# Combining the routed rows on TensorE in a two-layer gated attention and mixture-of-experts kernel

**Trace summary.** One profiled execution on the slowest core, in us unless ns is written; L12 is line 12 of the kernel. 1 busy time (PEld: TensorE's weight loads), 2 busy tenths in 40 slices (PEclk: granted clock), 3 DMA queues, 4 the chain that ended last, 5 costly groups with the idle time before them and its releaser, 6 DMA issues.

```text
span 338.3 us, 5264 instructions
## 1 busy us (share of the span) xinstructions
PE 271.1 (80%) x1553; PEld 189.6 (56%) x1553; DVE 190.2 (56%) x498; ACT 121.4 (36%) x339; POOL 93.2 (28%) x123
## 2 busy tenths in 40 slices
PE   0105378989999999989885999997899799999850
PEld 0004255757777777767653566765555466666630
DVE  2999884933333333323377887876489144444437
ACT  1572364221112222101145658986542122222110
POOL 3000330071444444223000000102102636664300
PEclk9999789999999999999996579999999799999995
DMA  6999993030222211110600000000300313331155
GB/s 210 433 424 417 425 394 127 0 94 17 63 71 69 65 62 64 47 37 33 232 33 0 1 2 1 2 2 2 126 1 5 103 34 93 95 94 64 65 175 217
DMA packets 9697, 37.22 MB, mean 110 GB/s; under 512 B 2752, under 2 KB 3776, under 8 KB 8384
## 3 DMA queue, kind: packets, MB, share of 16 engines
q1 hardware_dynamic: 4464, 24.70, 18.3%
q0 software_dynamic: 4224, 12.06, 10.9%
q10 hardware_dynamic: 976, 0.02, 0.2%
HBM read 28.66 MB, written 8.13 MB: 109 GB/s over the span
## 4 chain that ended last, share of the span: by engine, by line
PE 57%; DVE 19%; issue 7%; DMA 6%; POOL 5%; ACT 3%; POOLq 0%; SPq 0%; DVEq 0%; ACTq 0%
PE score L729 21%; PE bank L748 11%; PE bank L897 5%; PE score L886 4%; PE score L786 3%; PE bank L737 3%; POOL yd L405 3%; PE bank L909 2%; DMA x<-in_x 2%; DVE quant L954 2%; PE bank L759 2%; DVE tmp L954 2%; DMA rows<-xn,comes_from 2%; DVE x L1407 2%; PE score L689 2%
## 5 line engine op out<-in xcount | busy, mean ns | idle before, releaser
L729 PE MATMUL score<-W,tmp 128*128 x232 | 81.2, 486 | 1.1 <-issue 1.1
L748 PE MATMUL bank<-W,tmp 128*128 (+1 forms) x240 | 59.9, 380 | 0.2 <-DVE x L1344 0.2
L1334 DVE COPY tmp<-bank 128x384 f32<-128x384 f32 (+1 forms) x38 | 18.8, 495 | 71.7 <-PE bank L737 71.6
L405 POOL DMA_INDIRECT yd<-tmp,goes_to x38 | 37.5, 987 | 70.0 <-DVE tmp L1340 70.0
L729 PEld LDWEIGHTS score<-W,tmp 128*128 128x128 f32 x232 | 41.6, 193 | 20.7 <-issue 8.9
L397 POOL DMA_INDIRECT rows<-xn,comes_from x38 | 37.1, 976 | 27.4 <-DVE goes_to L1270 15.9
L748 PEld LDWEIGHTS bank<-W,tmp 128*128 128x128 f32 x240 | 42.0, 190 | 4.3 <-issue 0.4
L528 ACT ACTIVATE tmp<-score 128x341 f32<-128x341 f32 (+1 forms) x30 | 13.1, 436 | 55.2 <-PE score L729 55.2
L593 ACT ACTIVATE tmp<-score,negmax 128x256 f32<-128x256 f32 x64 | 29.6, 493 | 6.2 <-DVE negmax L1423 5.8
L521 ACT ACTIVATE tmp<-bank 128x256 f32<-128x256 f32 x38 | 14.6, 383 | 44.9 <-PE bank L759 44.9
L439 POOL TENSOR_TENSOR x<-x,rows 128x256 f32<-128x256 f32 x8 | 5.9, 738 | 68.8 <-DVE rows L1445 68.8
(11 more groups left out here) (177 smaller groups left out, 367.1 us busy)
## 6 DMA issues: line engine op xcount, KB each, us to landing
W<-in_w SPq DMA_DIRECT2D x4, 2132.0 KB, 22.0
W<-in_w SPq DMA_DIRECT2D x4, 1408.0 KB, 38.5
tmp<-yd SPq DMA_DIRECT2D x8, 512.0 KB, 5.6
xn<-rows POOLq DMA_DIRECT2D x4, 512.0 KB, 3.6
W<-in_w SPq DMA_DIRECT2D x1, 1066.0 KB, 10.6
ctx_t<-in_ctx_t SPq DMA_DIRECT2D x2, 512.0 KB, 6.1
x<-in_x SPq DMA_DIRECT2D x2, 512.0 KB, 8.1
ctx_n<-in_ctx_n SPq DMA_DIRECT2D x1, 1024.0 KB, 30.6
```

The source lines that it names most:

```text
L405: g.indirect_dma_start(out=l.yd, out_offset=bass.IndirectOffsetOnAxis(ap=goes_to[:, j:j + 1], axis=0), in_=yrow[j % RING], in_offset=None) ...
L729: last = mm(ps[bank][:, 0:n], tokens, cols(w, k * l.per_kb + at, n), start=(k == 0), stop=(k == KB - 1))
L748: last = mm(bank, hT[t % 2][:, c, :], cols(w, l.down + c * D, D), start=(c == 0), stop=(c == C - 1))
L1334: v.tensor_copy(hT[t % 2][:, 0:l.chunks, :].rearrange("p c t -> p (c t)"), ps[5][:, 0:l.chunks * P]).then_inc(l.hT_by_dve, 1)
```

**Old kernel.**

| what | value |
|---|---|
| time, three runs | 339.34, 339.74, 342.56 us (median 339.74) |
| the profiled execution: its time, its span | 340.09 us, 338.3 us |
| mean granted TensorE clock | 0.949 |
| PE busy | 271.1 us, 80% of the span |
| DVE busy | 190.2 us, 56% |
| ACT busy | 121.4 us, 36% |
| POOL busy | 93.2 us, 28% |
| share of the chain that ended last | PE 57%, DVE 19%, issue 7%, DMA 6%, POOL 5%, ACT 3% |

**Reference program.**

```python
x = x + tanh(g_xattn[0]) * xattn0(layernorm(x), ctx)            # FP8-rounded product
x = x + tanh(g_ffn[0]) * ffn0(layernorm(x))                     # mixture of experts
x = x + tanh(g_xattn[1]) * xattn1(layernorm(x), ctx, ctx)       # 8 heads, softmax
x = x + tanh(g_ffn[1]) * ffn1(layernorm(x))                     # mixture of experts

# ffn0: 8 experts, 2 chosen per token, gate applied to the expert's output
shared = silu(x @ sw1.T) * (x @ sw3.T) @ sw2.T
out = shared + sum_k gates[k] * expert_k(x)
# ffn1: the gate is applied to the expert's input; the two expert rows are only added
out = silu(xf @ sw1) * (xf @ sw3) @ sw2
out = out.at[token_idx].add(routed_out)
```

**Modification.**

- In the first mixture, ScalarE writes eight 128 x 128 diagonals of gates (identity times one gate per token) after the first late `silu`. For tiles 4 to 7 TensorE adds `x`, the first row by its diagonal and the second row by its diagonal into a PSUM bank (`combine`), and ScalarE copies the bank into `x` (`take_combined`). VectorE only takes the statistics of these tiles (`measure`).
- Two of these sums stand ahead of the second attention's first scores, in the place of two filling transposes; the other two stand behind the first two scores.
- At the entry to the routed tiles of both mixtures, the expert product of the first routed tile is issued ahead of the transposes of the second one.
- At the end, eight filling transposes are added, TensorE adds the two rows of tiles 0, 2, 4 and 6 in PSUM, and VectorE adds each of these sums to `x` in one operation; the odd tiles keep two. The store order is 1, 0, 3, 2, 5, 4, 7, 6.
- Two semaphores of the gated mixture are merged with others, with the same waits.

```diff
+        diag = [[xT[:, k, i * P:(i + 1) * P] for k in range(TOPK)] for i in range(NT // 2)]
...
-            for i in range(NT):
-                sp.wait_ge(x_final, i + 1)
+            for n in range(NT):
+                i = n + 1 - n % 2 * 2
+                sp.wait_ge(x_final, n + 1)
...
                 for i in range(l.late):
                     late_silu(i)
+                    if i == 0 and not l.gated_input:
+                        for j in range(NT // 2):
+                            for k in range(TOPK):
+                                at = k * NT + NT // 2 + j
+                                s.activation(diag[j][k], ident[:, :], ACT.Copy, scale=gate[:, at:at + 1]
+                                             ).then_inc(diags_ready, 1)
                     if i:
                         late_drain(i - 1)
...
+            def take_combined(j):
+
+                act.wait_ge(pairs_summed, j + 1)
+                s.activation(x[:, NT // 2 + j, :], ps[6 + j % 2][:, 0:D], ACT.Copy).then_inc(combined, 1)
+
             square_root(3, ACT.Exp, slice(0, 4))
+            take_combined(0)
+            take_combined(1)
             exps(0)
             for u in range(1, 2 * NT):
                 exps(u)
+                if u == 1:
+                    take_combined(2)
+                    take_combined(3)
                 drain(u - 1)
...
                         transpose_x(l.early)
+                        up(t + 1, after_t)
                         transpose_x(l.early + 1)
-                        up(t + 1, after_t)
                         return
...
-            pe.wait_ge(L[0].y_loaded[0], 16)
-            stay_busy(2)
+            def combine(j):
+
+                i = NT // 2 + j
+                pe.wait_ge(L[0].y_loaded[i // 2], 16)
+                pe.wait_ge(diags_ready, TOPK * (j + 1))
+                pe.wait_ge(L[0].late_added, j + 1)
+                at_least(pe, combined, j - 1)
+                bank = ps[6 + j % 2][:, 0:D]
+                mm(bank, ident[:, :], x[:, i, :], start=True, stop=False)
+                mm(bank, diag[j][0], pairs[:, i, 0, :], start=False, stop=False)
+                mm(bank, diag[j][1], pairs[:, i, 1, :], start=False, stop=True).then_inc(pairs_summed, 1)
+
+            combine(0)
+            combine(1)
             pe.wait_ge(var_ready, 3)
             stay_busy(6)
...
             scores(0)
             scores(1)
+            combine(2)
+            combine(3)
             for u in range(2, 2 * NT):
                 scores(u)
                 turn(u - 2)
+                if u == 4:
+                    pe.wait_ge(combined, NT // 2)
...
             mixture(L[1])
+            stay_busy(8)
+            for i in range(0, NT, 2):
+                pe.wait_ge(L[1].y_loaded[i // 2], 16)
+                for k in range(TOPK):
+                    last = mm(ps[i // 2][:, 0:D], ident[:, :], pairs[:, i, k, :], start=(k == 0), stop=(k == TOPK - 1))
+                last.then_inc(pairs_summed, 1)
...
+            def measure(i):
+
+                dve.wait_ge(combined, i - NT // 2 + 1)
+                statistics(i)
+
             normalise(3, row_of, q_normed, range(2))
             add_late(L[0], L[0].late - 1)
             maximum(0)
             maximum(1)
             normalise(3, row_of, q_normed, range(2, 4))
-            prepare(4)
+            measure(4)
+            measure(5)
             maximum(2)
             drain(0)
-            prepare(5)
-            prepare(6)
+            measure(6)
+            measure(7)
             maximum(3)
-            prepare(7)
...
             mixture(L[1])
-            for i in range(NT):
-                receive(L[1], i).then_inc(x_final, 1)
+            for j in range(NT // 2):
+                receive(L[1], 2 * j + 1).then_inc(x_final, 1)
+                dve.wait_ge(pairs_summed, NT // 2 + j + 1)
+                v.scalar_tensor_tensor(x[:, 2 * j, :], ps[j][:, 0:D], L[1].tg, x[:, 2 * j, :], ALU.mult, ALU.add
+                                       ).then_inc(x_final, 1)
```

More of the change, by code:

```diff
@@ L114, in __init__ @@
         if gated_input:
-            self.gates_ready, self.gates_split, self.gate_parts, self.gate_psum, self.slot_gates = (
-                own(n) for n in ("gates_ready", "gates_split", "gate_parts", "gate_psum", "slot_gates"))
+            self.gates_ready, self.gates_split, self.slot_gates = (
+                own(n) for n in ("gates_ready", "gates_split", "slot_gates"))
         self.transposed, self.xT_ready = own("transposed"), own("xT_ready")
@@ L249, in build @@
             sem(n) for n in ("var_ready", "sqrt_ready", "rstd_ready", "xn_ready"))
+        pairs_summed = sem("pairs_summed")
+        diags_ready, combined = sem("diags_ready"), sem("combined")
         x_final, out_stored = sem("x_final"), sem("out_stored")
@@ L773, in gates_to_slots @@
                 def gates_to_slots():
-                    pe.wait_ge(l.gate_parts, 1)
+                    pe.wait_ge(l.parts_ready, 2)
                     for m in range(TOPK * NT):
@@ L778, in gates_to_slots @@
                                   start=(m == 0), stop=(m == TOPK * NT - 1))
-                    last.then_inc(l.gate_psum, 1)
+                    last.then_inc(l.slot_psum, 1)
                 def late_up(i):
@@ L1288, in split_to_slots @@
                    parts[:, :, :].unsqueeze(3).to_broadcast([P, TOPK * NT, PARTS, ROUTED]), ALU.mult
-                   ).then_inc(l.gate_parts, 1)
+                   ).then_inc(l.parts_ready, 1)
             def slot_gates(l):
-                dve.wait_ge(l.gate_psum, 1)
+                dve.wait_ge(l.slot_psum, 2)
                 v.tensor_reduce(slot_gate[:, :], ps[6][:, 3 * P:3 * P + PARTS * ROUTED].rearrange(
```

**After the run.** Run time went down by 1.6%.

The changed kernel takes 334.62 us (median of four runs, 333.14 to 334.81), the kernel before 340.36 us (median of four). The ratio is 0.984, with a 95% interval from 0.980 to 0.988: faster by 1.6%.

What follows compares the result with a forecast made beforehand. The prediction took three places to lie on the path that ends last: the second attention's head, the end and the entry to the routed tiles. Sum: 339.7 - 5.5 - 1.3 + 0.6 = 333.5 us, range 331.3 to 338.2.

Steps and rivals of the forecast that it cites:

- the head of the second attention: Second attention's first scores: with the clock kept, the scores that began at 198.28 begin near 192.8, a gain of 5.5 us.
- the end: VectorE's last combining of eight tiles: four tiles drop to one operation, 1.8 us, counted as 1.3 us won for arriving rows.
- the entry to the routed tiles of the first mixture: First product 0.6 us earlier, second tile's transposes and copy exposed, about 1.2 us: net loss of 0.6 us.
- The two prices of the head: Second attention's head: 5.5 us gained if the clock is kept, held likelier; about 1.2 us if it still falls.
- a round of ScalarE: Second attention's head, clock kept: ScalarE sets the pace, with exponentials of about 1.95 us and a copy of 0.6 each step.
- The entry of the second mixture: Entry to the routed tiles of the second mixture, reordered like the first: counted as nothing.

**Why the time was right and part of the reasoning was not.**

The prediction was 333.5 us, made of 5.5 us won at the head of the second attention, 1.3 us won at the end and 0.6 us lost at the entry to the routed tiles of the first mixture. The measured median is 334.62 us. The head came out, the end came out with the wrong sign, and two stretches that were counted as zero moved by -1.79 and +0.89 us. That the total came so near is partly luck: the end missed by 2.6 us and another stretch by 0.9, and 1.8 us that nobody had counted stood against them.

**The main cause is the head**, the stretch from the second attention's first exponential to the scores behind its first values. With the combining of tiles 4 to 7 moved to TensorE and ScalarE, and nothing else changed, the kernel took 334.17 us against 337.68 us (ratio 0.988 [0.984, 0.993]), and the head fell from 17.53 to 10.69 us, the same as in the whole change (10.70). TensorE's sums in its idle stretch kept the granted clock at 1.00 (2.4 GHz), where it had been 0.50 (1.2 GHz) from 182 to 198 us, and a group of scores took 1.13 us instead of 2.08. The timed gain, 3.5 us, is less than the traces say. The traced execution of the kernel before had a mean granted clock of 0.949, and the seven beside this run 0.955 to 0.962; with only the order at the entries changed, its head took 16.80 us.

**The two prices of the head held, but a condition was left unsaid.** The prediction said that ScalarE sets the pace once the clock is kept, for 5.5 us, and that about 1.2 us go if the clock still falls. With the clock kept, ScalarE was busy for 7.81 of the 8.00 us from 182 to 190 us. With VectorE relieved and no work for TensorE in return, the clock fell and the head was 2.1 us shorter, of which 0.9 us come from a clock that rose again sooner. What the prediction didn't say is that the kept clock gives its 5.5 us only because VectorE is relieved too. Six matmuls that fill the idle stretch, with VectorE's work as before, kept the clock to 190 us and took only 1.5 us off the head, since TensorE then waited 3.96 us in one piece for VectorE's copy of a turn, and the clock fell in that wait. Filling and relief together take 6.8 us, more than the 3.6 of both added. At half clock TensorE is slow enough to hide most of VectorE's combining, and with VectorE late, a fast TensorE only idles. The change does both with the same instructions, and that is why it pays.

**Two smaller errors at the head cancelled, by luck.** The first exponential was to start when it did before. It started 1.04 us later: the two sums ahead of the scores ran from 176.41 to 179.16 us, longer than the two transposes that they replaced, and six filling transposes still stood behind them, so that the first scores began at 179.75 us. On the other side, the prediction let 12.05 us pass from the first exponential to those scores, and they took 10.70: a round of ScalarE (one step's exponentials and a copy) was counted as 1.95 + 0.6 = 2.55 us, and from one round to the next it took 2.27 us (186.81 to 189.08), which makes 1.1 us over four rounds. Net: 5.5 forecast, 6.83 - 1.04 = 5.8 in the traces.

**The end was the term with the wrong sign: 1.3 us won was forecast, 1.27 us were lost in the trace.** VectorE's saving was counted as four operations of about 0.45 us and the arrival of rows was allowed for; what TensorE's sums cost was not. TensorE is idle while the rows travel, its clock was 0.50 from 325 us on, and a sum of four matmul instructions was ready every 1.70 us at that clock, where the first one took 1.13 us. That is nearly as long as the 1.85 us in which VectorE combines two tiles by itself. VectorE waited 1.06, 0.31 and 0.31 us for sums, and 1.08 us for rows of the second pair of tiles. With the sums taken out again, the stretch from VectorE's first operation to the end was 9.5 us instead of 10.8. How much of the loss is the sums and how much is late rows stays open: there was no second wait for rows in that run, but with 18 transposes added in the head and the old end VectorE also waited 0.28 us for later rows. In the timed runs the loss doesn't show at all: without the sums the ratio to the kernel before was 0.985 [0.980, 0.991], with them 0.984 [0.980, 0.988].

**The entry to the routed tiles of the first mixture was right.** The second tile's transposes and copy, once hidden behind the first product, come out into the open: from the first gather to the first late product 87.66 us with only the order changed, against 87.01 us in two kernels with a filler in the attention and the old order, so 0.65 us where 0.6 was forecast. Between the kernel before and the changed one it is 0.4 us (88.38 and 88.82 us), since TensorE stood still once for 1.14 us in the first and for 0.97 us in the second; what caused these pauses isn't shown.

**The entry of the second mixture was counted as zero and gave 1.8 us in the traces.** The gathered rows of its second tile land about 2 us after the first. With the old order TensorE waits for them, its clock falls, and the first product takes 2.5 to 3.2 us; with the new one it works in that wait, and the product takes 1.8 us. From the first gather to the same scatter, three profiles with the new order show 35.60 us each with the clock at 1.00; four with the old one (the kernel before, the two with a filler, the one with the head alone) show 37.39, 36.03, 37.30 and 37.49, and the one with 36.03 is the one in which the clock did not fall. So by these profiles 0.4 us is the order and the rest the clock. With both entries reordered alone, the timed ratio is 1.001 [0.998, 1.003], and nine of the ten executions had a granted clock no higher than the kernel before. With the head changed as well, the new order took 332.76 us and the old one 334.17 us, with ranges that overlap. This stays open, since only one execution of each kernel has a trace.

**The loss of 0.89 us behind the second attention was not foreseen and has no instruction of the change in it.** The 16 filling transposes there took 3.43 us instead of 1.96 with the same instructions and the same idle time ahead of them. In the other seven profiles they took 1.96 or 1.97 us. The clock can differ from one execution to another of the same program: in 19 runs of the kernel before, the mean granted clock lay between 0.944 and 0.963. The activity window runs free of the program, says the Trainium skill (page "TensorE: Matmul & The Clock Gate", "Part 1: The HAM clock gate (the "warmup" mystery)"); that spread and the one 3.43 us are in keeping with it, but no kernel was traced twice here, so that the change did not cause this loss isn't shown.

**What to carry to other kernels.**

Where TensorE idles and then runs at half clock, look for the wait that would come next if it ran fast: filling the idle time alone won 1.5 us here and relieving the other engine alone 2.1 (0.9 of it from the clock), while work moved from the busy engine into the idle time of TensorE won 6.8. Before handing work to TensorE, price it at the clock that TensorE has at that place: the first sum at the end took 1.13 us and the later ones, in a stretch where TensorE had idled, 1.70 us each, and in the traces the end became longer. When two independent transfers are needed and the first has landed, let TensorE start on it; in the traces the gain there was more in the clock than in the order, and the timed runs leave it open. One profile shows one execution: before a difference of 1 us is put down to a change, look at the spread of the timed runs.

**What the runs showed of the hardware.**

Transposes kept the clock as well as matmuls did, and raised it again. With 18 transposes (2.18 us) in the idle stretch the granted clock stayed at 1.00 from 182 to 190 us, as with six matmuls (2.86 us). The Trainium skill (page "TensorE: Matmul & The Clock Gate", "Part 4: PE-mode transpose") says that transpose-mode work doesn't count as busy in the same way and does not engage the full clock. The traces disagree, in one execution each. In the changed kernel TensorE ran nothing but transposes from 230.41 to 237.2 us; the clock was at 0.50 from 232.5 to 235.5 us and at 1.00 again from 236 us:

```profile
232.00:234.00 2.00, 2.00 (x12) 2.00 (x11) 1.77 (x8) 1.28 (x1) 0.00 (x0) 0.52 0.00 0
234.00:236.00 2.00, 2.00 (x13) 2.00 (x12) 1.69 (x7) 0.09 (x1) 0.88 (x2) 0.62 0.03 12
236.00:238.00 2.00, 1.18 (x11) 0.94 (x9) 0.00 (x0) 1.97 (x4) 0.48 (x1) 1.00 0.95 371
```

How long TensorE idles does not fix when the clock falls. In the kernel before it fell during the idle stretch from 179.5 to 182.8 us (0.72 in the mean). With the entries reordered, TensorE idled for the same 3.35 us from 178.9 on, the clock was still 1.00 to 182 us, and the head took 16.80 us instead of 17.53. Differences of 1 us between two profiles of nearly the same kernel can be that alone.
